# Group 0 of the second norm, taken in two pieces of two batches

### What does this kernel compute?

```python
h = _layernorm(x) * (1 + ca) + sa
# _L0_attn_ref(h):
h1 = norm1(h) * w1 + b1
h = h + s4d(h1)                       # a long convolution along the tokens, by channel
g = norm2(h) * n2w + n2b              # the path that is changed
g = gelu(g @ fc1_w.T + fc1_b)         # 256 -> 1024
g = g @ fc2_w.T + fc2_b               # 1024 -> 256
x = x + ga * (h + g)
h = _layernorm(x) * (1 + cb) + sb
x = x + gb * tanh(h @ w @ aux1 @ aux2 + bias)
```

### What was edited?

For group 0 alone, each station of the second norm is issued twice, once for batches 0 and 1 and once for batches 2 and 3: statistics, rstd, nmr, zn, transposes, gT, g_hi and g_lo. Each piece counts its own step on the semaphores, so that all later groups wait for a value one higher. The transposes of group 0 put the two channel blocks of one piece side by side in one PSUM bank of tr, a bank for each piece; before, and still for groups 1 to 15, a bank holds one channel block of all four batches. fc1 of group 0 still waits for both pieces.

```diff
@@ -248,6 +248,12 @@
 
             return enumerate([slice(0, B // 2), slice(B // 2, B)] if isinstance(k, int) and k == G - 1 else [slice(0, B)])
 
+        def lead(i):
+
+            if isinstance(i, int) and i == -1:
+                return [(1, slice(0, B // 2)), (2, slice(B // 2, B))]
+            return [(i + 3, slice(0, B))]
+
         def latest(i):
 
             return isinstance(i, int) and i == G
@@ -288,6 +294,19 @@
                 piece, place = b // (B // 2), k * (B // 2) + b % (B // 2)
                 return tr[:, piece, place * P:(place + 1) * P]
             return fo[:, k, b * P:(b + 1) * P]
+
+        def znT_block(group_, k, b):
+
+            if isinstance(group_, int) and group_ == 0:
+                piece, place = b // (B // 2), k * (B // 2) + b % (B // 2)
+                return tr[:, piece, place * P:(place + 1) * P]
+            return tr[:, k, b * P:(b + 1) * P]
+
+        def znT_columns(group_, k, bs):
+
+            if isinstance(group_, int) and group_ == 0:
+                return tr[:, bs.start // (B // 2), k * C:(k + 1) * C]
+            return tr[:, k, bs.start * P:bs.stop * P]
 
         def z_bank(par):
 
@@ -546,7 +565,8 @@
                 if live(i - 1) and not latest(i):
                     rsqrt(1, i, 1 - par)
                 if live(i + 1):
-                    rsqrt(0, i + 2, 1 - par)
+                    for n, bs in lead(i):
+                        rsqrt(0, n, 1 - par, bs)
                 if live(i):
 
                     if isinstance(i, int):
@@ -690,8 +710,9 @@
                     gelu(4)
                     gelu(5)
                 if live(i + 1):
-                    act.wait_ge(nmr_done[0], i + 2)
-                    normed(zn, group(h, i + 1), 0, 1 - par, zn_done)
+                    for n, bs in lead(i):
+                        act.wait_ge(nmr_done[0], n)
+                        normed(zn, group(h, i + 1), 0, 1 - par, zn_done, bs)
                 if live(i):
                     gelu(6)
                 if live(i - 1):
@@ -711,13 +732,14 @@
                         channel_modulated(1, bs)
                     tanh()
                 if live(i + 1):
-                    act.wait_ge(zn_tr, i + 2)
                     if isinstance(i, int) and i == -1:
                         act.wait_ge(columns_in, 64)
-                    for k in range(KB):
-                        last = act.activation(gT[:, k, :], tr[:, k, :], ACT.Identity,
-                                              bias=n2b_c[:, k:k + 1], scale=n2w_c[:, k:k + 1])
-                    last.then_inc(gT_done, 1)
+                    for n, bs in lead(i):
+                        act.wait_ge(zn_tr, n)
+                        for k in range(KB):
+                            last = act.activation(gT[:, k, bs.start * P:bs.stop * P], znT_columns(i + 1, k, bs), ACT.Identity,
+                                                  bias=n2b_c[:, k:k + 1], scale=n2w_c[:, k:k + 1])
+                        last.then_inc(gT_done, 1)
 
             sweep(act, main, **STEPS)
 
@@ -978,11 +1000,13 @@
                 if live(i + 1):
                     if isinstance(i, int) and i == 0:
                         v.wait_ge(p_added, CONV_BANKS + 1)
-                    statistics(group(h, i + 1), 0, i + 2, 1 - par)
+                    for n, bs in lead(i):
+                        statistics(group(h, i + 1), 0, n, 1 - par, bs)
                 if live(i):
                     split_hidden(3)
                 if live(i + 1):
-                    shift(0, i + 2, 1 - par)
+                    for n, bs in lead(i):
+                        shift(0, n, 1 - par, bs)
                 if live(i):
                     for m in range(4, 8):
                         split_hidden(m)
@@ -996,12 +1020,14 @@
                 if latest(i):
                     output()
                 if live(i + 1):
-                    v.wait_ge(gT_done, i + 2)
                     if after(i):
                         v.wait_ge(fc1_mm, (i + 1) * MB)
-                    v.tensor_copy(g_hi[:, :, :], gT[:, :, :]).then_inc(g_hi_done, 1)
-                    v.wait_ge(g_hi_done, i + 2)
-                    low_part(g_lo[:, :, :], gT[:, :, :], g_hi[:, :, :], g_split)
+                    for n, bs in lead(i):
+                        tokens = slice(bs.start * P, bs.stop * P)
+                        v.wait_ge(gT_done, n)
+                        v.tensor_copy(g_hi[:, :, tokens], gT[:, :, tokens]).then_inc(g_hi_done, 1)
+                        v.wait_ge(g_hi_done, n)
+                        low_part(g_lo[:, :, tokens], gT[:, :, tokens], g_hi[:, :, tokens], g_split)
 
             v.wait_ge(p_added, CONV_BANKS)
             v.wait_ge(columns_in, 64)
@@ -1144,7 +1170,7 @@
             def main(i, par):
                 def fc1(m):
                     if m == 0:
-                        pe.wait_ge(g_split, i + 1)
+                        pe.wait_ge(g_split, i + 2)
                     if m >= 2 or after(i - 1):
                         pe.wait_ge(gelu_done, i * MB + m - 1)
                     terms = [(w, g, k) for k in range(KB) for w, g in ((fc1_hi, g_hi), (fc1_hi, g_lo), (fc1_lo, g_hi))]
@@ -1181,8 +1207,9 @@
                         fc2(m - FC2_LAG)
                 if live(i + 1):
                     if after(i):
-                        pe.wait_ge(gT_done, i + 1)
-                    transposes(lambda k, b: tr[:, k, b * P:(b + 1) * P], zn, zn_done, i + 2, zn_tr)
+                        pe.wait_ge(gT_done, i + 2)
+                    for n, bs in lead(i):
+                        transposes(lambda k, b: znT_block(i + 1, k, b), zn, zn_done, n, zn_tr, bs)
                 if live(i):
                     for m in range(MB - FC2_LAG, MB):
                         fc2(m)
```

### What does the profiler show before the change?

How to read it: one execution, slowest core, us unless ns; L and a number is a source line. 1 busy time by engine, 2 the same in 40 slices (tenths; PEclk the granted TensorE clock), 3 DMA queues, 4 the chain that set the end, 5 groups by cost and what they waited for, 6 DMA issues and landing times.

```text
span 681.2 us, 11825 instructions
## 1 busy us (share of the span) xinstructions
PE 597.1 (88%) x4331; PEld 528.1 (78%) x4331; DVE 517.5 (76%) x753; ACT 335.3 (49%) x618; POOL 302.0 (44%) x185
## 2 busy tenths in 40 slices
PE   4575666579997699999999999999999999999983
PEld 0363444469897598998999989989999899899973
DVE  3576999974444369888788888887888887878864
ACT  0846877840110435465473463654634636546423
POOL 3466999925567024324333243252342432522333
PEclk9657999999899699999999999999999999999996
DMA  7729970005863100022021020220210202202201
GB/s 215 203 42 259 237 174 0 0 1 125 195 149 121 35 1 1 1 63 63 0 62 34 28 62 0 62 62 0 62 40 21 62 0 62 62 1 63 62 1 63
DMA packets 58166, 45.80 MB, mean 67 GB/s; under 512 B 24205, under 2 KB 55570, under 8 KB 58138
## 3 DMA queue, kind: packets, MB, share of 16 engines
q1 hardware_dynamic: 56778, 45.41, 24.2%
q10 hardware_dynamic: 1360, 0.01, 0.1%
HBM read 32.79 MB, written 12.61 MB: 67 GB/s over the span
## 4 chain that ended last, share of the span: by engine, by line
PE 70%; POOL 11%; DVE 7%; DMA 4%; issue 3%; ACT 2%; SPq 1%; POOLq 0%; DVEq 0%; ACTq 0%
PE ps L1013 39%; PE ps L1163 27%; POOL h L510 5%; POOL z L496 4%; PE ps L1141 4%; DMA h<-in_L_attn_x_dram 1%; POOL rstd L504 1%; DMA w_raw<-in_L_attn_fc_w_dram 1%; DVE bn L734 1%; DMA mod_d<-modr 1%; DMA sa_t<-mod_d 1%; DVE nmr L771 1%; SPq L404 1%; DVE ps L734 1%; PE ps L1106 1%
## 5 line engine op out<-in xcount | busy, mean ns | idle before, releaser
L664 ACT ACTIVATE gel<-ps,fc1b_c 128x512 f32<-128x512 f32 x128 | 87.8, 686 | 191.3 <-PE ps L1013 145.4
L1163 PE MATMUL ps<-fc_hi,hid_hi 128*128 128x256 f32 x512 | 144.5, 282 | 0.1
L1163 PE MATMUL ps<-fc_hi,hid_lo 128*128 128x256 f32 x512 | 143.1, 280 | 0.0
L1163 PE MATMUL ps<-fc_lo,hid_hi 128*128 128x256 f32 x512 | 143.0, 279 | 0.0
L538 POOL TENSOR_TENSOR xr<-s,xr 128x1024 f32<-128x1024 f32 (+1 forms) x17 | 38.7, 2277 | 183.0 <-DVE s L957 183.0
L905 DVE TENSOR_TENSOR hid_lo<-gel,hid_hi 128x512 fp32r<-128x512 f32 x128 | 114.0, 890 | 4.4
L1013 PE MATMUL ps<-g_hi,fc_hi 128*128 128x512 f32 x256 | 103.5, 404 | 3.5 <-DVE g_lo L905 3.5
L1013 PE MATMUL ps<-g_lo,fc_hi 128*128 128x512 f32 x256 | 101.7, 397 | 0.0
L1013 PE MATMUL ps<-g_hi,fc_lo 128*128 128x512 f32 x256 | 101.7, 397 | 0.0
L1163 PEld LDWEIGHTS ps<-fc_hi,hid_hi 128*128 128x128 f32 x512 | 96.1, 188 | 4.1 <-DVE hid_lo L905 0.5
L1163 PEld LDWEIGHTS ps<-fc_lo,hid_hi 128*128 128x128 f32 x512 | 96.2, 188 | 3.8
(11 more groups left out here) (134 smaller groups left out, 1160.3 us busy)
## 6 DMA issues: line engine op xcount, KB each, us to landing
h<-in_L_attn_x_dram SPq DMA_DIRECT2D x16, 512.0 KB, 5.2
toep<-toep_d SPq DMA_DIRECT2D x32, 256.0 KB, 4.9
xr<-in_L_attn_x_dram SPq DMA_DIRECT2D x16, 512.0 KB, 4.6
out_dram<-tb SPq DMA_DIRECT2D x15, 512.0 KB, 3.2
toep_d<-kpad SPq DMA_DIRECT2D x2, 2048.0 KB, 12.1
w_raw<-in_L_attn_fc_w_dram SPq DMA_DIRECT2D x8, 256.0 KB, 4.9
wm<-in_L_wmod_dram SPq DMA_DIRECT2D x1, 1024.0 KB, 8.3
wm<-in_L_wmod_dram SPq DMA_DIRECT2D x1, 512.0 KB, 3.9
```

Of the source, the lines that this page charges most:

```text
L664: act.activation(gel[:, m % 2, :], f1[:, m % 2, :], ACT.Gelu, bias=fc1b_c[:, m:m + 1]).then_inc(gelu_done, 1)
L1163: last = pe.matmul(by_batch(acc)[:, b, :], g[:, ring, b * P:(b + 1) * P], w[:, m, :], start=m == 0 and n == 0 and b % 2 == 0, stop=m == MB ...
```

### What were the times without the change?

| what | value |
|---|---|
| time, median of 3 runs | 683.13 us (683.05 to 685.23) |
| the profiled execution | 682.97 us, span 681.2 us |
| PE busy | 597.1 us, 88% of the span |
| DVE busy | 517.5 us, 76% |
| ACT busy | 335.3 us, 49% |
| POOL busy | 302.0 us, 44% |
| chain that ended last | PE 70%, POOL 11%, DVE 7%, DMA 4%, issue 3%, ACT 2% |

### What was expected?

One chain up to the first fc1, then TensorE, was taken as the bound: savings of 3.25 us less 0.8, some 2.4, less 0.1 to 0.2 for added waits; 680.8 us expected, 8 times in 10 between 679.9 and 682.2.

### Faster or slower?

Run time stayed within half a per cent, down by 0.38%.

The changed kernel took 681.66 us (median of 20 runs, 679.64 to 684.43), the kernel before 684.18 us in the same comparison (20 runs, 682.60 to 686.92). The ratio is 0.9962, with a 95% interval of 0.9952 to 0.9972: faster by 0.38%, or 2.6 us (1.9 to 3.3); the medians are 2.5 us apart. The profiled execution took 682.16 us, its span was 680.4 us.

The account below looks back on a forecast made before the run.

Parts of the forecast that it names:

- Size and position: Start of the first fc1: near 227.0 us instead of 229.25, with 2.2 us staying if the clock rises as long after.
- The second rstd: GpSimd, second half of the columns: takes nearly the whole's 1.02 us, ends near 222.1 instead of 221.28, loses 0.8 us.
- The splits: From the end of gT to fc1, 2.0 us: second piece goes alone at about half length, saving 0.9 us.
- the transposes: Transposes of group 0: second piece goes alone at about half length, saving 0.95 of 1.94 us.
- zn and gT: Second piece alone at about half length: zn saves 1.0 of 2.07 us, gT 0.4 of 1.45.
- The clock: TensorE at fc1, open term: rising as long after the start or sooner keeps 2.2 us; no sooner than before, 1.1.
- the second branch: TensorE's clock rises no sooner than before: gained time runs at half clock, only 1.1 us stay, 682.0 us.

### Why was the prediction right in its time and wrong in two of its terms?

**The main cause.** The kernel is 2.5 us faster because the chain that nothing else hides, from the statistics of group 0 to the first fc1 matmul, became 2.37 us shorter (10.63 to 8.26 us), and TensorE bounds what follows. With the front (statistics to nmr) put back whole the chain was 8.70 us and the kernel still took 0.9967 of the time before; with only the front and zn in pieces it was 10.26 us and the time was 0.9995, no resolved difference. From the first fc2 to the end of the span all six profiled executions took between 444.7 and 445.2 us, so what is gained ahead of it reaches the end. About 1.9 of the 2.37 us come from the pieces in zn, the transposes, gT and the splits (g_hi and g_lo), and 0.4 us from the early first rstd.

**Size and position: right.** The forecast was that fc1 starts near 227.0 us and that some 2.2 us stay. fc1 started at 226.88, and in the medians 2.5 us stayed. The time forecast, 680.8 us, is below the 681.66 measured, though the gain is a little larger: it was counted from the three runs of 683.13 us, where 20 runs of the same kernel gave 684.18.

**The second rstd: wrong.** It was taken to last nearly as long as the power of all 4 columns (1.02 us), to end near 222.1 us and to cost 0.8 us. It cost nothing. The two powers of 2 columns took 1.47 us together, so the second ended at 221.61; and at that moment ScalarE was still at the first piece of zn. The four zn calls ran without a break from 221.14 to 223.22. Without the second rstd, the statistics to nmr being whole, fc1 came 0.44 us later and not 0.8 sooner. What counted at this station was the first piece: its power started 0.12 us sooner and was shorter, and zn could start 0.42 us earlier.

**The splits: wrong.** The second piece was taken to go alone at half length through every station, which gave the splits 0.9 us. They gave nothing of their own: from the first cast to fc1 it was 2.01 us whole (227.24 to 229.25) and is 2.27 us in pieces (224.61 to 226.88). VectorE works through both pieces back to back, and four calls cost 0.26 us more than two. The account that fits the trace counts the waits for a first piece: from zn to the transposes 1.23 us instead of 2.22, from there to gT 1.19 instead of 1.98, from there to the splits 1.05 instead of 1.48. These save 0.99, 0.79 and 0.43 us; with the 0.42 ahead of them and less the 0.26 behind they make 2.37. Against the forecast, rstd brought 1.2 us more (a gain of 0.42 for a loss of 0.8), the splits 1.2 us less (a loss of 0.26 for a gain of 0.9) and the transposes 0.16 less (0.79 for 0.95); zn and gT came out within 0.03. That the two large errors cancelled was luck.

**The clock: neither branch is the rule.** The forecast left open whether TensorE's clock, at 0.50 after the pause, rises as long after the start of fc1 as before, or no sooner in time, with 1.1 us left. In the one profiled execution of each kernel it rose at 232.64 us before and at 232.81 after, and 1.22 us were left at the first fc2, as in the second branch. But the rise keeps no fixed distance from fc1: it came 3.4 us after the start of fc1 in the kernel before, 5.9 in the changed one, 3.0 with the front whole and 5.6 with only the front and zn in pieces. From fc1 to the first fc2 these took 7.23, 8.38, 7.06 and 8.23 us, against 5.71 at full clock. So these executions paid 1.35 to 2.67 us for the clock, and one profiled pair can't tell what the change is worth. With TensorE kept at 1.00 through the pause, by matmuls that nobody reads, the chain was 1.87 us shorter with the change and fc1 to fc2 took the same 5.71 us: so 1.87 of the 2.37 us need no half clock. The other 0.50 lie between the starts of zn and gT, where the transposes are: the change saves 1.78 us there at half clock (4.20 to 2.42) and 1.28 at full (3.26 to 1.98). Among the 20 runs of the changed kernel the fastest, 679.64 us, had the highest mean granted clock over the execution, 0.961; but the median of that mean is 0.954 over these 20 runs and 0.954 over 18 runs of the kernel before, which shows no clock that favours the change. The stage ahead scatters too: it ended between 217.2 and 219.3 us in the profiled executions. How the difference between 2.5 us in the medians and 1.22 us in the pair divides between the two isn't measured.

The Trainium skill, in "TensorE: Matmul & The Clock Gate" (What's actually happening), says that what gates the clock runs freely and doesn't reset when a kernel starts, so that the moment of the change varies by ±500 ns. The four rises, one execution each of four kernels, vary as well, but by 2.9 us (3.0 to 5.9 us after the start of fc1), so here that figure is too small.

**Banks.** With a PSUM bank for each piece, ScalarE read the first piece while TensorE still wrote the second (gT starts at 223.56, the transposes end at 224.38). Whether that needs the new layout isn't shown: pieces in the old one, where both would share the two banks, were not tried.

### What carries over to other kernels?

Where a chain passes through several engines and nothing hides it, cut in two what goes through it, and count its new length as the wait for the first piece at each station, plus the whole length at the last one, where that one, as VectorE here, works through both pieces without a break. Look for the stations whose second piece waits for its own engine rather than for the one ahead: there it costs nothing that the second piece arrives late. The pieces that one engine writes and another reads lay in different banks here; that this is needed was not tested. Where the clock rises right behind the chain, compare positions in the trace over several executions, or hold the clock up in both kernels, before putting a price on one pair of profiles.

### What did the runs show of the hardware?

A tiny VectorE operation waited out a GpSimd add. The variance of the first piece, 2 columns, took 0.64 us and ended at 219.99 us, the add that GpSimd had started at 218.78 ended at 219.97; with only the front and zn in pieces it was again 0.64 us, to 218.59, beside an add that ended at 218.57. Where the same operation began as the add ended (220.59, with the front whole) it took 0.17 us. It cost little here, because the next user of the result was GpSimd itself. The Trainium skill, "SBUF — State Buffer" (Who interferes with whom), says that VectorE's tensor_scalar can take the pair of ports that it shares with GpSimd, and that the one that comes second waits until the other is done; the trace agrees, 0.64 us against 0.17.

Matmuls that do no work paid for themselves: filling the pause with 35 of them made the kernel before faster, 681.04 us against 683.98 (0.9956), because the eight transposes took 1.09 us instead of 1.94 and fc1 began at full clock (5.71 us from there to the first fc2 instead of 7.23).
